# Unread transposes in TensorE's pauses, and VectorE for the copies of turned probabilities

### What does this kernel compute?

```python
# attention: 16 heads of 64, one shared key and value head, a null key ahead
q = (layernorm(x) @ Wq) * scale;  k, v = split(layernorm(x) @ Wkv)
sim = q @ concat(null_k, k).T + concat(null_bias, attn_bias)
sim = where(causal_mask | ~mask, -max, sim)          # softmax over the keys
out = layernorm((softmax(sim) @ concat(null_v, v)) @ Wo)
# first layer: 16 experts, each takes its 128 best tokens (of 2048)
x = x + expert_choice_ffn(out)       # router, top 128 per expert, gelu FFN
# second layer
y = gated_moe(x)                     # 8 experts of 128, top 2, and a shared one
x = x + top2_ffn(y)                  # 8 experts, 1024 hidden, top 2
```

### What was edited?

It does four things.

1. On TensorE it adds transposes of the identity to the identity, whose results nobody reads. `busy(bank, n)` writes n of them to one place of a PSUM bank that is free there, with no semaphore. There are 5 for each tile of `keys_values_pe`, 28 behind the query projection, 28 behind the scores, 6 behind the first turn, 14 behind the turn of the row, 4 behind the logits, 26 at the start of the experts, 34 at the start of the gated stage, and 30 and 24 around its last turn.
2. `keep` moves from ScalarE to VectorE, with the same two waits.
3. On ScalarE the rescaling factor is computed ahead of the last group of exponentials, with a wait for the last difference of maxima.
4. TensorE waits for `unseen_kept` once ahead of the query tiles, since bank 3 of `pS` holds what is kept there.

```diff
@@ keys_values_pe
                     ins.then_inc(xn_t, 1)
+                    for _ in range(5):
+                        pe.transpose(pT[:, 1, 0:P], ident[:], ident[:])
@@ attention, TensorE
+                    def busy(bank, n):
+
+                        for _ in range(n):
+                            pe.transpose(bank, ident[:], ident[:])
+
                     projected = pe.snap(keys_values_pe(pe))
+                    pe.wait_ge(unseen_kept, 1)
...
                         ins.then_inc(q_proj, 1)
+                        busy(pS[:, 3, 0:P], 28)
                         pe.wait_ge(q_ready, nq * 2 + 2)
...
                                 ins.then_inc(s_done, 1)
+                        busy(pT[:, 1, 0:P], 28)
...
                         turn(0)
+                        busy(pT[:, 1, 0:P], 6)
                         for g in range(1, 4):
...
                         turn_row(nq)
+                        busy(pS[:, 3, 0:P], 14)
                         turn_heads(nq + 1)
                         route(nq)
+                        busy(pS[:, 3, 0:P], 4)
                         project(nq + 1)
@@ attention, ScalarE
-                        def keep(g):
-                            act.wait_ge(t_done, nk * 4 + g + 1)
-                            if g >= 2:
-                                act.wait_ge(pv_done, done(nk * 4 + g - 1))
-                            act.activation(PT[:, g % 2].rearrange("p h q -> p (h q)"), pT[:, g % 2], ACT.Copy).then_inc(pt_ready, 1)
-
-                        exps(0)
-                        for g in range(1, 4):
+                        for g in range(3):
                             exps(g)
-                            keep(g - 1)
+                        act.wait_ge(k_step, done(nk * KSTEP + NEGATED[3]))
                         act.activation(st[:, ALPHA], st[:, DIF], ACT.Exp).then_inc(alpha_ready, 1)
-                        keep(3)
+                        exps(3)
@@ attention, VectorE
                         put(17, dve.tensor_copy(st[:, MAX], st[:, TMAX]))
+
+                        def keep(g):
+                            dve.wait_ge(t_done, nk * 4 + g + 1)
+                            if g >= 2:
+                                dve.wait_ge(pv_done, done(nk * 4 + g - 1))
+                            dve.tensor_copy(PT[:, g % 2].rearrange("p h q -> p (h q)"), pT[:, g % 2]).then_inc(pt_ready, 1)
+
+                        keep(0)
+                        keep(1)
                         dve.wait_ge(alpha_ready, nk + 1)
                         put(18, dve.tensor_tensor(O[:], O[:], bcast(st[:, ALPHA], DH), ALU.mult))
                         put(19, dve.tensor_tensor(st[:, LEN], st[:, LEN], st[:, ALPHA], ALU.mult))
+                        keep(2)
+                        keep(3)
@@ expert_phase, TensorE
+                            for _ in range(26):
+                                pe.transpose(pX[:, 0:P], ident[:], ident[:])
                             turn(0)
@@ gated stage, TensorE
+                    def busy(n):
+
+                        for _ in range(n):
+                            pe.transpose(pG[:, 0:P], ident[:], ident[:])
+
+                    busy(34)
                     pe.wait_ge(f_in, 48)
...
                     pe.wait_ge(hid_ready, LAST + 1)
+                    busy(30)
                     turn(pe, pU[:], 0)
+                    busy(24)
```

### What does the profiler show before the change?

One profiled execution on the slowest core, in us unless ns is written; L12 is line 12 of the kernel. 1 busy time (PEld: TensorE's weight loads), 2 busy tenths in 40 slices (PEclk: granted clock), 3 DMA queues, 4 the chain that ended last, 5 costly groups with the idle time before them and its releaser, 6 DMA issues. The chain is left out here.

```text
span 853.6 us, 14267 instructions
## 1 busy us (share of the span) xinstructions
PE 681.3 (80%) x4385; PEld 624.7 (73%) x4386; DVE 477.6 (56%) x1023; ACT 341.7 (40%) x739; POOL 401.6 (47%) x515
## 2 busy tenths in 40 slices
PE   0767777710599999669999998996999999999980
PEld 0666667600499989656888877886899899999980
DVE  3353554368511111163988788974677864676740
ACT  1243435210033323224333343324766665667750
POOL 2132112000144455432565556643687766887883
PEclk9767585555699999869999999997999999999995
DMA  8961490040059998289010102007676564572221
GB/s 235 146 166 39 111 338 0 6 121 4 7 171 322 314 314 231 39 288 332 13 38 26 38 26 76 13 5 238 207 221 200 141 187 87 171 207 40 41 48 21
DMA packets 91760, 111.56 MB, mean 131 GB/s; under 512 B 9632, under 2 KB 80672, under 8 KB 91296
## 3 DMA queue, kind: packets, MB, share of 16 engines
q1 hardware_dynamic: 74032, 89.66, 34.4%
q0 software_dynamic: 11536, 14.30, 9.1%
q10 hardware_dynamic: 6112, 6.61, 2.3%
HBM read 93.84 MB, written 17.32 MB: 130 GB/s over the span
## 5 line engine op out<-in xcount | busy, mean ns | idle before, releaser
L1939 POOL DMA_INDIRECT out<-nyg,si x51 | 82.2, 1611 | 17.9 <-issue 17.9
L1538 POOL TENSOR_TENSOR hidl<-sums,hidh 128x512 fp32r<-128x512 f32 x40 | 52.2, 1305 | 76.4 <-ACT hidh L1726 76.4
L121 POOL TENSOR_TENSOR held<-ones 128x1 f32<-128x1 f32 x137 | 44.8, 327 | 90.1 <-DMA acc<-myg,si 34.2
L1358 POOL DMA_INDIRECT nG<-ytab,gi x54 | 77.4, 1434 | 16.3 <-issue 16.2
L2051 ACT ACTIVATE nh<-npH,c_sb 128x288 f32<-128x288 f32 x128 | 63.5, 501 | 45.4 <-PE npH L1992 44.8
L1851 DVE SCALAR_TENSOR_TENSOR xc<-pY,W,xc 128x264 f32<-128x264 f32 x160 | 67.3, 484 | 0.0
L1611 PE MATMUL pU<-xparts,gparts 128*128 128x512 f32 x240 | 65.3, 408 | 1.3 <-DVE xparts L1782 1.3
L1611 PE MATMUL pG<-xparts,gparts 128*128 128x512 f32 x240 | 63.1, 398 | 1.7 <-ACT sums L1711 1.7
L1104 PEld LDWEIGHTS mpH<-mXT,w_sb 128*128 128x128 f32 x512 | 61.2, 196 | 1.8 <-DVE mXT L1135 1.1
L1104 PE MATMUL mpH<-mXT,w_sb 128*128 128x128 f32 x512 | 61.5, 280 | 0.7 <-DVE mXT L1135 0.7
L1622 PE MATMUL pY<-dparts,hidh 128*128 128x264 f32 x320 | 60.4, 284 | 0.0
(11 more groups left out here) (412 smaller groups left out, 1857.3 us busy)
## 6 DMA issues: line engine op xcount, KB each, us to landing
w_sb<-in_w SPq DMA_DIRECT2D x32, 1024.0 KB, 8.4
w_sb<-in_v SPq DMA_DIRECT2D x30, 1024.0 KB, 8.9
bias_sb<-in_bias SPq DMA_DIRECT2D x4, 1024.0 KB, 14.7
gw<-in_wgate SPq DMA_DIRECT2D x17, 128.0 KB, 2.2
gw<-in_wup SPq DMA_DIRECT2D x17, 128.0 KB, 2.4
acc<-zrow SPq DMA_DIRECT2D x1, 2056.0 KB, 25.6
sums<-acc SPq DMA_DIRECT2D x4, 514.0 KB, 5.7
x_sb<-in_x SPq DMA_DIRECT2D x1, 2048.0 KB, 10.8
```

What stands on the lines that cost most here:

```text
L121: pool.tensor_tensor(held[:, n:n + 1], ones[:, 0:1], ones[:, 0:1], ALU.mult)
L1358: pool.indirect_dma_start(G[:, n], None, ytab, bass.IndirectOffsetOnAxis(ap=gi3[:, n:n + 1], axis=0)).then_inc(gathered, 16)
L1538: pool.tensor_tensor(hidl[:, s % 2], hid[:, s % 2], hidh[:, s % 2], ALU.subtract).then_inc(lo_ready, 1)
L1939: pool.indirect_dma_start(result, bass.IndirectOffsetOnAxis(ap=si3[:, n:n + 1], axis=0), yg[:, n], None, bounds_check=B * N - 1, oob_is_er ...
```

### How long did it take before?

| | us |
|---|---|
| Median of 3 runs | 859.65 |
| Lowest, highest | 858.2, 859.97 |
| Profiled execution, its own time | 855.36 |
| Its span in the profile | 853.6 |

### What was predicted before the run?

TensorE at half clock in attention, dropped by pauses in every key step, was taken as the bound. Attention -20.9 and later openings -3.5 made -24.4 us: 855.36 to 831.0, plus 4.3 for the median, 835 us; range 826 to 860.

### What happened to the run time?

New time over old: 0.974, so faster.

The changed kernel takes 836.18 us (median of 4 runs, 833.58 to 841.62), the kernel before 858.92 us in its 4 runs on the same chip (857.91 to 859.97). The ratio is 0.974, 95% interval 0.969 to 0.979. The profiled execution took 833.58 us, with a span of 831.8 us; that of before took 855.36 and 853.6.

What follows compares the result with a forecast made beforehand.

Steps and rivals of the forecast that it cites:

- Transposes count like any product: TensorE's clock: unread transposes hold or raise it as products do; the rival that they don't: 881 us, chance 0.18.
- A pause drops the clock, narrow work behind it does not bring it back: TensorE in attention: waits for ScalarE, 4.29 us in every key step, drop the clock; narrow products leave it at half speed.
- Price of 0.11 and 0.22 us: TensorE: each further unread transpose comes 0.11 us behind the last at the high clock, 0.22 at the low one.
- Key steps -12.8 and scores -1.8: Attention: four key steps each end 3.2 us earlier, -12.8; scores at full clock in two steps, -0.9 each, -1.8.
- no change: Third rival: half clock is hidden because ScalarE and VectorE set the pace; about 859 us, chance 0.02.
- Overlong 28: +3.6, second tile -1.6: Behind the query projection: 28 fillers outlast a 1.25 us wait, +1.8 in two tiles; second tile's L492 3.57 to 1.94.
- Five fillers: 0, up to 3 more if the clock is kept through the projection: Five transposes per tile before attention cost nothing; up to 3 us gained if clock stays up through query projection, not summed.
- After each tile -8.3: Behind each query tile's attention: turned heads -0.9 and output projection -1.9 at full clock; three tiles, -8.3 us.
- Partly, a fall in the second query tile: Second rival: clock falls where fillers leave 2 us, as there; half the gain lost, 848 us, chance 0.14.
- Experts -1.7, fillers ending with the data: Experts' opening: 26 fillers end about when gathered rows arrive; first 32 products 5.49 to 3.73 us, -1.7.
- Gated stage 0: Gated stage's opening: 34 fillers hidden in a 13.5 us wait; first products wait for a weight load, so 0.
- Last stage +0.6 and -2.4: Last stage's opening: 30 and 24 fillers end after VectorE's last step, +0.6; products behind the boundary 5.5 to 3.1, -2.4.

Runs made afterwards that it cites:

- with ten: The changed kernel with 10 instead of 28 filling transposes between the query projection and the null column: 836.54 us, ratio 0.977 to the kernel before.

### Why was the prediction right?

The forecast was 835 us, 24.4 less in the profiled execution; that execution took 21.8 less and the median is 836.18. The mechanism is the one named, and the steps compare so:

- *Transposes count like any product.* Right, shown twice: the clock rises behind stretches of transposes alone, and products in their place give the same time.
- *A pause drops the clock, narrow work behind it does not bring it back.* Right, and more: with narrow fillers in place of the pauses it is down too (0.61 while busy 98% of the time).
- *Price of 0.11 and 0.22 us.* Right: 28 in 3.22 to 3.28 us, 26 cold in 5.57 us.
- *Key steps -12.8 and scores -1.8.* Measured -15.2 for the -14.6 of both. In the first step the last turn, forecast for 56.1, came at 55.49, and the last addition ends 12.6 us behind the start of the first one (58.76 - 46.15), where 13.3 was forecast and 16.6 had been before. The copies stood in VectorE's free time as worked out, and ScalarE holds none.
- *Copies and clock together.* The rival "no change" said ScalarE sets the pace. Alone the copies are worth nothing and the fillers 18.6 us, as the text on the rivals assumed.
- *Overlong 28: +3.6, second tile -1.6.* The tiles changed by -0.5, -1.3 and +1.5. The third is the term as forecast, a little smaller. In the first it is hidden behind the projection's own gain, 5.89 to 3.83 us. What I had not seen is that the bias's load stands next in line: with ten, 1.0 of the 1.55 us won in the first tile turned into a wait, and the clock fell behind it.
- *Five fillers: 0, up to 3 more if the clock is kept through the projection.* The second branch came true in this execution: 2.1 us by the change, 2.75 against the run without the five. In two others most of it was missing, so a fixed term would have been wrong as well.
- *After each tile -8.3.* Measured -8.7 (2.7, 2.8 and 3.2): heads 1.97 to 1.09, projection 5.49 to 3.69.
- *Partly, a fall in the second query tile.* It did fall there, after 2.09 us of waiting, but rose after 6.8 us with the fillers of the key step, instead of the 17 of the earlier trace rows. Against the first tile the null column takes 0.4 us more and the key step 1.0: some 1.4 us, not half of the gain.
- *Experts -1.7, fillers ending with the data.* The term that was mis-sized. All 26 ran at half clock and started 1.4 us late, so the turn comes 1.4 us later than in the kernel before; against it stand 1.65 us less for the first products and 0.3 for the turn, net about -0.5. The first execution lost another 2 us in the choice of tokens, where its products fell in a half-clock stretch (5.41 us for 3.74); the second one did not.
- *Gated stage 0.* Right: its first product comes 13.7 us behind the experts' last with the 34 as without them, 13.5.
- *Last stage +0.6 and -2.4.* Both are seen at its start (+0.6, -2.3), and nothing at its end: in the third piece the clock falls where it had held before, and that piece takes 10.2 us instead of 8.2. The term took no account of a fall of the clock a little later. Over the stage TensorE is busy 1.2 us less and idle as much more than before. As the stage takes 268 to 274 us in the profiles of kernels which are the same there, it stays open how much of a gain at its front could last.

Attention gave 24.1 for 20.9 forecast, and all else lost 2.3 (0.4 of it a later start of attention) where 3.5 were to be gained: misses of 3 and 6 us, of opposite sign. That the sum came within 3 us is in part luck.

### What carries over to other kernels?

Where TensorE waits again and again for a few us between narrow products, first ask what the clock does there, and fill the waits with transposes that nobody reads: each costs 0.11 us at full clock and 0.22 at half, needs a free corner of a PSUM bank and no semaphore, and here they gave 18.6 us. Trimming them to the wait can make the next wait show (here a load of bias, in one execution), and with it cost more clock than was trimmed. Here the copies on VectorE paid only once TensorE was at full clock, so test both parts together; and a short stretch at full clock bought ahead of a long stage need not reach that stage's end.

### What did the runs show of the hardware?

- TensorE busy for 199 of 201 us with 8-column fillers ran at a mean clock of 0.59. Its busy share alone did not tell its clock.
- At half clock an instruction with 8 columns came 0.22 us behind the last, as one with 128 does (28 in 6.14 us and 26 in 5.57 us). A narrow filler saved nothing.
- Unread transposes and unread products of 128 columns had the same price and the same effect.
- With the same code and the same inputs, the clock changed at other moments from one execution to the next: in the first query projection, in attention's second and third query tile, in the choice of tokens and in the first pieces of the last stage. Attention took 117.6, 118.8, 120.4 and 120.4 us in four executions of the same attention code, and 1.5 us of it is the first projection (3.83 us in the first two, 5.31 and 5.43 in the others). That may be a good part of the scatter of 10 us between single runs; the kernel before scattered about as much (850.74 to 861.33).
